# A graph network with two layer norms on one core: the scan's message and the comparisons' mask in PSUM, scatters without an index bound

**Profiler page.** The page is one execution under the profiler, slowest core; times in us unless marked ns, Lnnn a source line. Parts: engine busy times, 40 slices in busy tenths (PEclk is TensorE's granted clock), DMA queues, the critical chain, the costliest instruction groups (busy, mean ns, idle before and its releaser), DMA issues.

```text
span 3343.8 us, 50023 instructions
## 1 busy us (share of the span) xinstructions
PE 2292.0 (69%) x12152; PEld 1860.9 (56%) x12152; DVE 1659.9 (50%) x6518; ACT 750.3 (22%) x2065; POOL 2570.2 (77%) x2070
## 2 busy tenths in 40 slices
PE   5767666666765666556563876776777777763998
PEld 4545455554554555555553876676667666761333
DVE  5666666666666444444441532333233333322998
ACT  2434333433443000000000000000000000001999
POOL 7777777777777888888888888888888878886443
PEclk8777777877776555555555977777777777776999
DMA  7666666666665555555554554544454445434987
GB/s 195 201 200 194 194 197 202 194 197 201 200 201 173 107 87 87 89 91 86 87 87 70 138 104 100 109 93 103 100 109 94 101 98 111 96 72 92 295 294 254
DMA packets 410726, 476.86 MB, mean 143 GB/s; under 512 B 164561, under 2 KB 258606, under 8 KB 410674
## 3 DMA queue, kind: packets, MB, share of 16 engines
q1 hardware_dynamic: 216802, 311.68, 31.7%
q0 software_dynamic: 150528, 61.61, 18.9%
q10 hardware_dynamic: 43344, 103.04, 8.0%
HBM read 298.33 MB, written 180.49 MB: 143 GB/s over the span
## 4 chain that ended last, share of the span: by engine, by line
POOL 55%; issue 24%; DMA 10%; DVE 6%; PE 3%; ACT 1%; POOLq 0%; DVEq 0%; ACTq 0%; SPq 0%
POOL early L422 24%; POOL ax L429 14%; POOL axe L429 11%; POOL hd L436 6%; DMA ax<-sums,addi_b 6%; DMA axe<-sums,addi_a 4%; DVE late L855 2%; DVE late L862 1%; PE pD L1008 1%; DVE late L880 1%; DVE late L824 1%; DVE late L881 0%; ACT late L581 0%; PE pB L986 0%; ACT sums L568 0%
## 5 line engine op out<-in xcount | busy, mean ns | idle before, releaser
L422 POOL DMA_INDIRECT early<-in_x,gidx x784 | 802.4, 1023 | 241.5 <-issue 238.4
L429 POOL DMA_INDIRECT ax<-sums,addi_b x392 | 628.7, 1604 | 130.6 <-issue 116.1
L429 POOL DMA_INDIRECT axe<-sums,addi_a x392 | 613.4, 1565 | 119.5 <-issue 109.7
L1008 PE MATMUL pD<-vals,early 128*128 128x64 f32 x1960 | 336.4, 347 | 316.8 <-ACT sums L568 316.8
L1008 PEld LDWEIGHTS pD<-vals,early 128*128 128x128 f32 x1960 | 322.7, 259 | 336.8 <-issue 336.8
L568 ACT ACTIVATE sums<-pD 128x256 f32<-128x256 f32 x196 | 75.3, 384 | 1891.6 <-DMA ax<-sums,addi_b 1137.3
L986 PE MATMUL pB<-ident,middle 128*64 128x128 f32 x3136 | 474.5, 324 | 31.5 <-DMA middle<-axe 31.5
L436 POOL DMA_INDIRECT hd<-hsc,sput x392 | 396.5, 1011 | 124.2 <-issue 107.8
L986 PEld LDWEIGHTS pB<-ident,middle 128*64 128x64 f32 x3136 | 451.1, 169 | 40.9 <-issue 31.7
L824 DVE SCALAR_TENSOR_TENSOR early<-srow,scolf,upto 128x128 f32<-128x128 int32 (+3 forms) x392 | 200.0, 547 | 515.7 <-PE pD L1008 511.9
L1008 PE MATMUL pD<-vals,late 128*128 128x64 f32 x784 | 189.3, 423 | 282.5 <-ACT sums L568 280.9
(11 more groups left out here) (115 smaller groups left out, 3244.2 us busy)
## 6 DMA issues: line engine op xcount, KB each, us to landing
srow<-in_src_row SPq DMA_DIRECT2D x294, 256.0 KB, 4.0
middle<-axe SPq DMA_DIRECT2D x392, 128.0 KB
axe<-zero ACTq DMA_DIRECT2D x96, 512.0 KB
late<-in_xt SPq DMA_DIRECT2D x98, 256.0 KB, 3.6
ax<-zero ACTq DMA_DIRECT2D x98, 256.0 KB
hd<-late SPq DMA_DIRECT2D x98, 256.0 KB
keep<-nf_row SPq DMA_DIRECT2D x196, 128.0 KB, 3.2
late<-hd SPq DMA_DIRECT2D x98, 256.0 KB, 3.1
```

Of the source, the lines that this page charges most:

```text
L422: nc.gpsimd.indirect_dma_start(rows[:, r, g % G, half_row:half_row + D], None, x, at(gidx[:, b * 2 * G + g:b * 2 * G + g + 1])).then_inc(p ...
L429: nc.gpsimd.indirect_dma_start(table_, at(addi[ph][:, col:col + 1]), sums[:, b % 2, g, :], None, compute_op=ALU.add).then_inc(into, 16)
L1008: ins = nc.tensor.matmul(half(pD, q)[:, i * D:(i + 1) * D], lhs, vals[:, q, j * D:(j + 1) * D], start=(j == i), stop=(j == js[-1]))
```

**Old kernel.**

- median of 3 runs: 3345.14 us (3344.98 to 3350.0)
- profiled execution, its span: 3345.53 us, 3343.8 us
- busy: GpSimd, TensorE, VectorE, ScalarE: 77%, 69%, 50%, 22%
- first pass, GpSimd's first gather to its last: 4.6 to 1050 us
- 32 scatters into hd: 1053.6 to 1097.5 us
- pass a, pass b, last pass: to about 1840, to about 3070, to 3343.8 us
- GpSimd's wait for the load of hsc before the first scatter: 3.60 us
- shortest gather of the first pass, shortest scatter into hd: 0.95 us, 0.98 us
- upto: memset and affine_select, 128x2048 bf16: 1.83 us, 2.09 us
- chain that ended last: GpSimd, issue, DMA, VectorE: 55%, 24%, 10%, 6%

**Computes.**

```python
def _L0_gnn_ref(x, edge_index, W_edge, b_edge, W_res, b_res):
    src, dst = (edge_index[0], edge_index[1])
    msg_in = jnp.concatenate([x[dst], x[src] - x[dst]], axis=-1)
    msg = jax.nn.relu(msg_in @ W_edge + b_edge)
    agg = jax.ops.segment_max(msg, dst, num_segments=x.shape[0])
    agg = jnp.where(jnp.isfinite(agg), agg, 0.0)
    return agg + x @ W_res + b_res

def _spmm(vals, rows, cols, x, n):
    return jax.ops.segment_sum(vals[:, None] * x[cols], rows, num_segments=n)

# x: (100000, 64) f32; src, dst: (50000,) random, sorted by dst; edge_weight: (50000,)
x = _layernorm(x + _L0_gnn_ref(x, [src, dst], W_edge, b_edge, W_res, b_res))
a = clip(sigmoid(alpha), 1e-7, 1 - 1e-7)
ax = _spmm(edge_weight, src, dst, x, n)
ax = a * _spmm(edge_weight, src, dst, ax, n)
return _layernorm(x + clip(nan_to_num(ax - x), -10, 10))
```

**Patch.** The scan of the first pass reads the biased message from PSUM, where ScalarE now writes its first 64 rows back, and ScalarE writes the other 64 to SBUF in an operation of its own. The mask of the comparisons becomes one 128x512 f32 table which is copied to PSUM between the passes. The scatters into hd have no bound; a skipped row goes to a row of its own behind the 100,352 of the nodes. The indices are loaded in two parts, and hd is stored and the rows for its scatters loaded some batches sooner.

```diff
@@ -19,9 +19,9 @@
 RING = 4
 AHEAD = 3
 FILL = 8
+EARLY = NB // RING * RING - RING
 KB = 112
 BLK = 2 * KB
-SKIP = 1 << 23
 BIG = 3.0e38
 FMAX = 3.4028234663852886e38
 EPS = 1e-5
@@ -126,14 +126,14 @@
             return t[0:P * c, :].rearrange("(p c) d -> p c d", p=P)
 
         axe = [table(f"axe{g}", LT, D) for g in range(G)]
-        ax2, hd = table("ax2", NT, D), table("hd", NPAD, D)
+        ax2, hd = table("ax2", NT, D), table("hd", NPAD + L, D)
         hrow = table("hrow", P, ET * D)
         pen_row, nf_row = table("pen_row", 1, L), table("nf_row", 1, L)
         h_rows, out_rows, ax2_rows = by_partition(hd, C), by_partition(out, C), by_partition(ax2, C)
         axe_rows = [by_partition(t, ET) for t in axe]
 
         ident, flip = sb("ident", [P, P]), sb("flip", [P, P])
-        upto = sb("upto", [P, G, EB], bf16)
+        upto = sb("upto", [P, EB])
         wmsg, wless, bias = sb("wmsg", [P, 2 * D]), sb("wless", [P, D]), sb("bias", [P, 1])
         wself, wnode, wmean = sb("wself", [D + 1, D]), sb("wnode", [D + 1, D]), sb("wmean", [D + 1, 1])
         zero = sb("zero", [P, 16 * D])
@@ -141,6 +141,7 @@
         gidx = sb("gidx", [P, NB * 2 * G], i32)
         scol, sput, tot = (sb(n, [P, ET], i32) for n in ("scol", "sput", "tot"))
         addi = {ph: sb(f"addi_{ph}", [P, ET], i32) for ph in "ab"}
+        unread = sb("unread", [P, ET], i32)
         scolf, query, first = (sb(n, [P, ET]) for n in ("scolf", "query", "first"))
         wgt = {"a": sb("wcol", [P, ET]), "b": sb("wcol2", [P, ET])}
         move = {ph: sb(f"move_{ph}", [P, ET]) for ph in "ab"}
@@ -224,17 +225,18 @@
             return pQ[:, (g // 2) * EB + (g % 2) * (BLK + 1):(g // 2) * EB + (g % 2 + 1) * (BLK + 1)]
 
         pT, pM = half(pX, 0), half(pX, 1)
+        pUpto = half(pQ, 0)
         pR = [pT, pM, half(pQ, 0), half(pQ, 1)]
 
-        idx_loaded, runs_loaded, weights_loaded, finds_loaded, cols_loaded, rows_stored = (
-            sem(n) for n in ("idx_loaded", "runs_loaded", "weights_loaded", "finds_loaded", "cols_loaded", "rows_stored"))
-        prep, ident_made, masks_made, set_up, runs_made, wcat_made, blocks_made, cols_made, spares_made, alpha_exp, zero_made, tables_zeroed = (
+        idx_loaded, idx_rest, runs_loaded, weights_loaded, finds_loaded, cols_loaded, rows_stored = (
+            sem(n) for n in ("idx_loaded", "idx_rest", "runs_loaded", "weights_loaded", "finds_loaded", "cols_loaded", "rows_stored"))
+        prep, ident_made, masks_made, set_up, runs_made, wcat_made, blocks_made, cols_made, spares_made, alpha_exp, zero_made, tables_zeroed, upto_placed = (
             sem(n) for n in ("prep", "ident_made", "masks_made", "set_up", "runs_made", "wcat_made", "blocks_made", "cols_made",
-                             "spares_made", "alpha_exp", "zero_made", "tables_zeroed"))
+                             "spares_made", "alpha_exp", "zero_made", "tables_zeroed", "upto_placed"))
         holds, setup_chain, mid_chain = sem("holds"), sem("setup_chain"), sem("mid_chain")
         p1_gath, p1_srow, p1_keep, p1_hout = (sem_ring(n) for n in ("p1_gath", "p1_srow", "p1_keep", "p1_hout"))
-        p1_msg, p1_xT, p1_xTs, p1_b, p1_run, p1_mm, p1_step, p1_srch, p1_rel, p1_acc, p1_found, p1_copy = (
-            sem(n) for n in ("p1_msg", "p1_xT", "p1_xTs", "p1_b", "p1_run", "p1_mm", "p1_step", "p1_srch", "p1_rel", "p1_acc", "p1_found", "p1_copy"))
+        p1_msg, p1_lin, p1_xT, p1_xTs, p1_b, p1_run, p1_mm, p1_step, p1_srch, p1_rel, p1_acc, p1_found, p1_copy = (
+            sem(n) for n in ("p1_msg", "p1_lin", "p1_xT", "p1_xTs", "p1_b", "p1_run", "p1_mm", "p1_step", "p1_srch", "p1_rel", "p1_acc", "p1_found", "p1_copy"))
         p1_guard, p1_used, p1_sum, p1_cent, p1_sq, p1_var, p1_sd, p1_recip, p1_factor, p1_h = (
             sem(n) for n in ("p1_guard", "p1_used", "p1_sum", "p1_cent", "p1_sq", "p1_var", "p1_sd", "p1_recip", "p1_factor", "p1_h"))
         phase = {}
@@ -256,7 +258,9 @@
                 sp.wait_ge(sem, value)
                 sp.sem_inc(holds, 1)
 
-            sp.dma_start(gidx[:, :], gidx_in).then_inc(idx_loaded, 16)
+            soon = 2 * 2 * G
+            sp.dma_start(gidx[:, 0:soon], gidx_in[:, 0:soon]).then_inc(idx_loaded, 16)
+            sp.dma_start(gidx[:, soon:], gidx_in[:, soon:]).then_inc(idx_rest, 16)
             sp.dma_start(runs[:, :, :], runs_in.rearrange("p (a c) -> p a c", a=4)).then_inc(runs_loaded, 16)
             for dram, tile in ((w_edge[D:2 * D, :], wmsg[0:D, 0:D]), (w_edge[0:D, :], wmsg[D:P, 0:D]), (w_edge[D:2 * D, :], wless[D:P, :]),
                                (w_res, wmsg[D:P, D:2 * D]), (w_res, wself[0:D, :]), (b_res, wself[D:D + 1, :]),
@@ -291,6 +295,9 @@
             def store_hd(b, r):
                 hold(n_hd, done(b))
                 sp.dma_start(h_rows[:, ds(b * CH, CH), :], hdr[:, r, :].rearrange("p (c d) -> p c d", c=CH)).then_inc(n_hout[r], 16)
+
+            def load_scatter(b, r):
+                sp.dma_start(hsc[:, r, :], hrow[:, ds(b * (G * D), G * D)]).then_inc(b_hin[r], 16)
 
             def windows(b, r, k):
                 after(sp, p1_step, done(b - RING))
@@ -302,7 +309,12 @@
                     load_xn(b + RING, r)
                 if not (isinstance(b, int) and b < RING):
                     store_h(b - RING, r)
-                    store_hd(b - RING, r)
+                if not (isinstance(b, int) and b < 2):
+                    store_hd(*last_of(b, r, k, 2)[0:2])
+                if isinstance(b, int) and 0 <= b - EARLY < RING:
+                    n = b - EARLY
+                    sp.wait_ge(p1_hout[n], 16)
+                    load_scatter(n, n)
             over(sp, NB, windows, tail=1)
 
             a, bb = phase["a"], phase["b"]
@@ -310,13 +322,8 @@
             def load_made(b, r):
                 sp.dma_start(hring[:, r, :], hrow[:, ds((NB - 1) * G * D - b * (G * D), G * D)]).then_inc(a["in"][r], 16)
 
-            def load_scatter(b, r):
-                sp.dma_start(hsc[:, r, :], hrow[:, ds(b * (G * D), G * D)]).then_inc(b_hin[r], 16)
-
-            for b in range(NB - RING, NB):
+            for b in range(NB - 2, NB):
                 store_hd(b, b % RING)
-            for b in range(RING):
-                load_scatter(b, b)
             sp.wait_ge(p1_step, NB)
             for b in range(RING):
                 load_srow(b, b, a["srow"])
@@ -397,6 +404,7 @@
 
         @block.gpsimd
         def _(pool):
+            nc.gpsimd.iota(unread[:, :], pattern=[[1, ET]], base=NPAD, channel_multiplier=ET).then_inc(masks_made, 1)
             nc.gpsimd.memset(ident[:, :], 0.0).then_inc(prep, 1)
             pool.wait_ge(prep, 1)
             nc.gpsimd.affine_select(out=ident[:, :], in_=ident[:, :], compare_op=ALU.not_equal, fill=1.0, base=0,
@@ -404,18 +412,20 @@
 
             def masks():
                 nc.gpsimd.memset(flip[:, :], 0.0).then_inc(prep, 1)
-                nc.gpsimd.memset(upto[:, :, :], 1.0).then_inc(prep, 1)
+                nc.gpsimd.memset(upto[:, :], 1.0).then_inc(prep, 1)
                 pool.wait_ge(prep, 3)
                 nc.gpsimd.affine_select(out=flip[:, :], in_=flip[:, :], compare_op=ALU.not_equal, fill=1.0, base=1 - P,
                                         pattern=[[1, P]], channel_multiplier=1).then_inc(masks_made, 1)
-                nc.gpsimd.affine_select(out=upto[:, :, :], in_=upto[:, :, :], compare_op=ALU.is_ge, fill=0.0, base=0,
-                                        pattern=[[P, G], [-1, EB]], channel_multiplier=1).then_inc(masks_made, 1)
+                nc.gpsimd.affine_select(out=upto[:, :], in_=upto[:, :], compare_op=ALU.is_ge, fill=0.0, base=EB - P,
+                                        pattern=[[-1, EB]], channel_multiplier=1).then_inc(masks_made, 1)
                 nc.gpsimd.iota(spare["a"][:, :], pattern=[[0, G]], base=L, channel_multiplier=1).then_inc(masks_made, 1)
                 nc.gpsimd.iota(spare["b"][:, :], pattern=[[P, G]], base=NPAD, channel_multiplier=1).then_inc(masks_made, 1)
 
             pool.wait_ge(idx_loaded, 16)
             for b in range(NB):
                 r = b % RING
+                if b == 2:
+                    pool.wait_ge(idx_rest, 16)
                 after(pool, p1_xT, done(b - RING))
                 for g in range(2 * G):
                     half_row = (g // G) * D
@@ -433,8 +443,8 @@
                 r, col = b % RING, b * G + g
                 if g == 0:
                     pool.wait_ge(b_hin[r], 16 * (b // RING + 1))
-                nc.gpsimd.indirect_dma_start(hd, at(sput[:, col:col + 1]), hsc[:, r, g * D:(g + 1) * D], None,
-                                             bounds_check=NPAD - 1, oob_is_err=False).then_inc(b_hs[r], 16)
+                nc.gpsimd.indirect_dma_start(hd, at(sput[:, col:col + 1]), hsc[:, r, g * D:(g + 1) * D],
+                                             None).then_inc(b_hs[r], 16)
 
             for r in range(RING):
                 pool.wait_ge(n_hout[r], 16 * turns(r))
@@ -494,7 +504,9 @@
                 q = r % 2
```

(27 more changed lines are left out.)

**Estimate beforehand.** GpSimd, issuing indirect DMAs one after another, was taken to bound every pass but the last. Savings of 37 + 14 + 10 + 4 + 3 + 1 = 69 us gave 3276 us, range 3245 to 3312 us.

**Outcome.** The edit saved 2.2% of the run time.

The kernel after took 3272.38 us (median of 4 runs, 3269.11 to 3277.96) beside 3345.49 us of the kernel before on the same chip: 0.978 of it, 95% interval 0.9763 to 0.9797, or 73 us less. The profiled execution spans 3267.4 us, 76.4 us less than the one before.

The account below looks back on a forecast made before the run.

Parts of the forecast that it names:

- Message read from PSUM, so that the scan stops holding the gathers: First pass: gathers starting under VectorE's scan no longer wait for its end; 0.38 us a batch, 37 us in all.
- Mask in PSUM, so that the comparisons of pass b stop holding the adds: Pass b: the mean add, 1604 ns, falls by about 35 ns, 14 us over 392 adds.
- Scatters without a bound, as short as a gather: Scatters into hd: may fall from their shortest, 0.98 us, to a gather's 0.95 us; 10 us.
- The rival, that an unbounded scatter might cost 0.2 us more: Scatters into hd: 0.2 us more for each of 392, 78 us, giving 3364 us; slower by over 0.2% had 0.05.
- the earlier load of hsc saves its wait, 4 us: GpSimd's wait for the load of hsc, before the scatters into hd, goes away; 4 us.
- The smaller mask: The comparisons' mask, made smaller, saves 3 us.
- the first gather: Start of the first pass: the first gather comes earlier, saving 1 us.
- ScalarE's second operation: First pass, the split bias operation: lies beside GpSimd's path, so no term in the sum.

**Why the prediction was right in the sum, and which step of it missed.**

**The main cause.** GpSimd hands out 784 gathers one after another in the first pass, and those that started under VectorE's scan waited for its end when the scan had both operands in SBUF. Reading the message from PSUM ended that. Put alone into the kernel before, it took 3306.5 us against 3343.7 us, 37 us less (ratio 0.9889, 0.9874 to 0.9904); with the scan alone put back into SBUF, the kernel after took 3314.9 us, 42 us more than its 3272.4 us (measured apart from each other; by their ratios to before, 0.9912 against 0.978, it is 44 us). The mean gather went 1023 to 978 ns and 969 to 1022 ns. So the scan is 37 to 44 us of the 73 us.

**Message read from PSUM, so that the scan stops holding the gathers: forecast 37 us.** Right in mechanism and size. In the trace before, the gathers that began under a scan or at most 0.25 us ahead of one were 38.8 us in sum above 0.97 us, in 69 of 784; in the trace after, none of the excess that is left, 16.6 us above 0.96 us, stands beside a scan. What the prediction left out is that a gather freed from the scan can meet another of VectorE's operations: away from the scans the excess above 0.96 us was 12.8 us before and 17.4 us with the scan alone changed. The way of reading was to ask how long the same instruction is when nothing runs beside it, and what ran beside the long ones. The Trainium skill states what fits this in "GPSIMD Engine Reference", section "Specifications": GpSimd's SBUF interfaces are shared with VectorE, and there is contention with VectorE's instructions that have two inputs in SBUF. The traces agree: a gather that began 0.11 us into the scan took 1.94 us with two inputs in SBUF, one that began 0.12 us into it 0.95 us with one (the kernel before with the scan alone changed).

**Mask in PSUM, so that the comparisons of pass b stop holding the adds: forecast 14 us.** Right: the adds into ax2 lost 10.8 us with the whole change, and 13.9 us (628.7 to 614.8 us) with the whole change but for the bound; the scatters without a bound make the first add behind them longer and hide 3.1 us of it. With the mask put back into SBUF the adds and the scatters among them took 12.2 and 2.6 us more, and pass b 14.9 us. In pass a, where each comparison is only 128 wide, the adds moved by 4 ns (1565 to 1561).

**Scatters without a bound, as short as a gather: forecast 10 us** (0.03 us over 392 would be 12 us). The scatters did fall by about that, though a part of it is lost again: the 392 scatters lost 14.7 us, of which 11 us are the bound's (27 to 28 ns each, the same with 21% of the rows skipped and with none), and most of the rest are stalls beside the comparisons, 2.6 us of which came back with the mask put back into SBUF. Less the 3.1 us in the adds, the bound's net worth is 8 us of GpSimd's time. That the skipped rows are now written, 2.7 MB more, cost nothing that shows: a bound that skips them and one that skips nothing gave 3281.3 and 3282.4 us. (The prediction called this 21% more rows; 21% of the rows were skipped, so 27% more are written.) The rival, that an unbounded scatter might cost 0.2 us more, was wrong in sign.

**The step that missed: "the earlier load of hsc saves its wait, 4 us".** It saved 0.6 us (3.6 to 3.0 us). The wait was named by the load because that came last, but GpSimd also waits there for the last store of the nodes' rows to hd, which follows VectorE's last node operation and which the change doesn't hasten. The trace before has both, that operation, the store, the loads and the first scatter:

```profile
1048.90 0.68 DVE L693 TENSOR_TENSOR late<-pD,inv 128x512 f32<-128x512 f32 x1
...
1049.67 0.33 SPq L293 DMA_DIRECT2D hd<-late  x1
...
1050.06 1.88 SPq L314 DMA_DIRECT2D hsc<-hrow  x4
...
1053.62 1.02 POOL L436 DMA_INDIRECT hd<-hsc,sput  x1 [3.60 <-DMA hsc<-hrow]
```

After, with the rows for the scatters loaded long before, only the store is left between the operation and the scatter:

```profile
1002.16 0.69 DVE L709 TENSOR_TENSOR late<-pD,inv 128x512 f32<-128x512 f32 x1
...
1002.94 0.33 SPq L297 DMA_DIRECT2D hd<-late  x1
...
1006.07 0.99 POOL L446 DMA_INDIRECT hd<-hsc,sput  x1 [3.01 <-issue]
```

From the end of the operation, 1002.85 us, to the scatter are 3.2 us, before they were 4.0 us. So, as an estimate from these two distances, the load held the scatter only 0.8 us longer than the store did, and no more than that could be had. With the bound put back alone, which changes nothing ahead of the first scatter, the same operation came later, after the last gather, and the wait became 9.15 us, at about the same distance, 3.0 us:

```profile
1006.15 0.68 DVE L709 TENSOR_TENSOR late<-pD,inv 128x512 f32<-128x512 f32 x1
...
1006.92 0.33 SPq L297 DMA_DIRECT2D hd<-late  x1
...
1009.85 1.02 POOL L446 DMA_INDIRECT hd<-hsc,sput  x1 [9.15 <-issue]
```

Why it came later is open. That is also where the first pass stands now: the other engines were hidden behind GpSimd before, and with gathers this fast they end about when it does. In that run the gathers ended at 1000.7 us and the scatters began at 1009.9 us; in the kernel after it was 1003.1 and 1006.1 us. The chain of waits of the kernel after, by engine, shares of the span, has less of GpSimd and more of the others than before, when it was 55% GpSimd, 6% VectorE and 3% TensorE:

```profile
POOL 46%; issue 17%; DMA 13%; DVE 11%; PE 9%; ACT 2%; SPq 0%; DVEq 0%; ACTq 0%; POOLq 0%
```

With so near a tie the chain takes now one way, now the other: with the mask back in SBUF it was 60% GpSimd, with the bound back 44%.

**The small terms and what was not foreseen.** The smaller mask gave 2.8 us of 3 forecast (from 4.8 us between the gathers to 2.0 us), the first gather 1.9 us of 1 (it started at 4.60 us before, at 2.72 us after). The last pass was 3.8 us shorter, but over the seven kernels measured (before, after and the five experiments) it ranges from 272.8 to 276.7 us with no change to it, so this belongs to no part. The shortest gather fell from 0.95 to 0.94 us, and the mean of the gathers of up to 0.97 us from 0.956 to 0.943 us, which over 784 is about 10 us. It is 0.95 us with the scan alone changed, 0.94 us in the kernel after with its scan, its mask or its bound put back. So none of these makes it; the cause was not tried and stays open. The forecast sum, 69 us, came close to the measured 73 us because this, the last pass and the larger scatter term made up for the wait that stayed; that part of the agreement is luck.

**ScalarE's second operation** took ScalarE from 750.3 to 806.6 us busy and, as forecast, lies beside GpSimd's path: the kernel before with this operation and the scan from PSUM alone still got the 37 us.

**What to carry to other kernels.**

Where GpSimd's indirect DMAs set the pace, look in the timeline for those that are longer than their shortest, and at what VectorE has under them; an operand of VectorE that TensorE or ScalarE makes anyway can stay in PSUM, at no more VectorE time here (scan 1277 to 1263 ns, comparisons 547 to 543 ns). Give each scatter an index that is valid, in rows that nobody reads, rather than a bound: 28 ns each here, less 3 us in all on the adds behind them. When one engine's wait names what came last, look for the second wait behind it before counting on the time, and expect that the engines which hid behind the bottleneck come into view.

**What the runs showed of the hardware.**

The stop is one-sided, and only at a gather's start. In the timeline of the kernel before, a gather that began 0.02 us ahead of a scan ran its usual 0.95 us under it; one that began 0.27 us into a scan took until 0.76 us after the scan's end:

```profile
717.65 0.95 POOL L422 DMA_INDIRECT early<-in_x,gidx  x1 [0.30 <-issue]
...
726.52 1.76 POOL L422 DMA_INDIRECT early<-in_x,gidx  x1 [0.30 <-issue]
```

```profile
717.67 1.28 DVE L706 TENSOR_TENSOR_SCAN run<-keep,run 64x512 f32<-64x512 f32 x1 [2.08 <-ACT run L497]
...
726.25 1.27 DVE L706 TENSOR_TENSOR_SCAN run<-keep,run 64x512 f32<-64x512 f32 x1
```

The scans took 1.27 to 1.28 us in both cases. The line is sharp: of the gathers before that began during a scan, the nine that began up to 0.09 us into it took 0.95 or 0.96 us, and the next three, at 0.10 us, took 1.94 or 1.95 us. The Trainium skill, "SBUF — State Buffer", section "SBUF: two separate sides", has the shared pair of interfaces go to whichever starts first, for the whole instruction, with the other fully blocked. The first half of that agrees with the gather of 1.76 us; a scan blocked by a gather appears in no row here, though the gather of 0.95 us was ahead of its scan.

The price of a stop follows from this: a gather and its issue take 1.26 us, a scan 1.27 us, so nearly each scan met the start of one; 69 of them stopped it, and where in the scan the start fell set the loss, 0.4 us on average (38.8 us over 98 scans), far less than the scan's length.
